# Cross-attention and a low-rank feed-forward: split products replaced by native fp32 in two token halves

**Profiler page.** One profiled execution on the slowest core, in us unless ns is written; L12 is line 12 of the kernel. 1 busy time (PEld: TensorE's weight loads), 2 busy tenths in 40 slices (PEclk: granted clock), 3 DMA queues, 4 the chain that ended last, 5 costly groups with the idle time before them and its releaser, 6 DMA issues.

```text
span 114.8 us, 2431 instructions; the slowest of 8 cores (108.7 to 114.8 us)
## 1 busy us (share of the span) xinstructions
PE 93.9 (82%) x759; PEld 77.9 (68%) x759; DVE 86.0 (75%) x143; ACT 59.0 (51%) x103; POOL 62.2 (54%) x61
## 2 busy tenths in 40 slices
PE   3956999658999299939999379989799999967980
PEld 3946993427885277828888279777689987746950
DVE  0665337999699943899859999995747999997191
ACT  5041239306399448994668523942099855560200
POOL 6652704782883040677178473349918999990000
PEclk9996569996799958999599975599999999998599
DMA  3899989992000000000000000000000000000027
GB/s 53 202 294 295 298 242 360 291 283 114 0 3 0 0 0 0 6 3 0 6 0 0 6 0 3 6 0 0 0 0 0 3 6 0 0 0 0 0 90 275
DMA packets 3267, 8.14 MB, mean 71 GB/s; under 512 B 491, under 2 KB 568, under 8 KB 3000
## 3 DMA queue, kind: packets, MB, share of 16 engines
q1 hardware_dynamic: 3256, 8.00, 23.2%
HBM read 6.95 MB, written 1.05 MB: 70 GB/s over the span
## 4 chain that ended last, share of the span: by engine, by line
PE 41%; DVE 22%; issue 21%; ACT 5%; DMA 5%; SPq 2%; DVEq 1%; ACTq 0%
DMA wk_raw<-in_Wk 5%; PE bank L400 5%; PE bank L348 4%; DVE wq L907 4%; PE bank L354 4%; DVE xt L907 4%; PE bank L330 4%; PE bank L275 3%; DVE xt L687 3%; PE bank L311 2%; PE bank L297 2%; PE bank L317 2%; PE bank L268 2%; PE bank L512 2%; PE bank L312 2%
## 5 line engine op out<-in xcount | busy, mean ns | idle before, releaser
L923 POOL TENSOR_TENSOR pw<-pt,pw 77x512 f16<-77x512 f32 x8 | 10.1, 1263 | 15.6 <-ACT pw L647 15.6
L642 ACT ACTIVATE pt<-bank 77x512 f32<-77x512 f32 x16 | 9.5, 591 | 10.0 <-PE bank L317 9.8
L330 PE MATMUL bank<-vs,pw 77*128 77x33 bf16 x320 | 11.0, 182 | 4.3 <-DVE pw L721 4.3
L330 PEld LDWEIGHTS bank<-vs,pw 77*128 77x128 f16 x320 | 9.6, 100 | 4.7 <-issue 4.6
L678 ACT ACTIVATE pt<-bank,vec 128x512 f32<-128x512 f32 x16 | 10.8, 703 | 2.7 <-DVE wq L687 1.3
L696 DVE TENSOR_REDUCE mneg<-bank 128x4 fp32r<-128x308 f32 x16 | 7.0, 472 | 5.9 <-PE bank L297 5.9
L494 PE MATMUL bank<-mid,v 128*128 128x512 f32 (+1 forms) x40 | 10.1, 354 | 0.2 <-DVE mid L896 0.2
L317 PEld LDWEIGHTS bank<-ident_r,mneg 128*77 128x77 f32 x64 | 7.8, 166 | 3.4 <-issue 1.3
L721 DVE TENSOR_TENSOR pw<-pt,pw 77x512 f16<-77x512 f32 (+1 forms) x9 | 8.1, 898 | 0.9
L267 PE MATMUL bank<-xt,wq 128*128 128x512 f32 x16 | 7.7, 478 | 1.1 <-DVE xt L798 1.1
L923 POOL TENSOR_TENSOR wq<-x,wq 128x512 fp32r<-128x512 f32 x4 | 5.7, 1441 | 5.1 <-DVE wq L812 4.2
(11 more groups left out here) (123 smaller groups left out, 264.7 us busy)
## 6 DMA issues: line engine op xcount, KB each, us to landing
xs<-in_x SPq DMA_DIRECT2D x4, 256.0 KB, 3.9
x<-in_Wq SPq DMA_DIRECT2D x4, 256.0 KB, 11.7
xn<-in_V SPq DMA_DIRECT2D x1, 1024.0 KB, 8.7
u_raw<-in_U SPq DMA_DIRECT2D x1, 1024.0 KB, 10.8
out<-x SPq DMA_DIRECT2D x4, 256.0 KB, 2.2
wk_raw<-in_Wk SPq DMA_DIRECT2D x3, 256.0 KB, 6.2
wv_raw<-in_Wv SPq DMA_DIRECT2D x1, 768.0 KB, 11.6
row_all<-in_rows SPq DMA_DIRECT2D x1, 512.0 KB, 12.5
```

The costliest lines, as they stand in the source:

```text
L330: mm = pe.matmul(o, w[a], vs[:, h, b, :], start=(n == 0), stop=(n == len(terms) - 1))
L642: act.activation(pt[0:N, h % 4, :], src, ACT.Exp).then_inc(exp_done, 1)
L923: pool.tensor_tensor(o, a, hi, ALU.subtract).then_inc(done, 1)
```

**Timings so far.**

| what | value |
|---|---|
| median of 3 runs | 115.41 us (115.04 to 117.25) |
| span of the profiled execution (its own time, slowest of 8 cores) | 114.8 us (cores: 108.7 to 114.8) |
| mean granted TensorE clock of that core | 0.881 of full speed |
| TensorE busy | 93.9 us (82%), 759 instructions |
| VectorE busy | 86.0 us (75%), 143 instructions |
| GpSimd busy | 62.2 us (54%), 61 instructions |
| ScalarE busy | 59.0 us (51%), 103 instructions |
| read from memory | 6.95 MB |

**Reference program.**

```python
h  = layer_norm(layernorm(x), norm_g, norm_b)          # x: 512 tokens x 512 per core
c  = layer_norm(ctx_768, tnorm_g, tnorm_b)             # 77 keys x 384
q, k, v = h @ Wq + bq, c @ Wk + bk, c @ Wv + bv        # 16 heads of 32
x  = x + softmax(q k^T / sqrt(32)) v                   # per head
P  = layernorm(x) @ U1                                 # 512 -> 128
H  = gelu(P @ V1 + b1)                                 # 128 -> 2048
out = x + (H @ U2) @ V2 + b2                           # 2048 -> 128 -> 512
```

**Modification.** All splits go: each product is taken once, in native fp32 (the shift by the maxima, from `ident_r`, stays fp32r). The tokens go through in two halves of 256, whose stages are interleaved in TensorE's order. Key weights are loaded ahead of x and projected first, the values after the first scores. Two heads share one exponent over 512 columns. The second normalisation is applied while x is turned, by a product with a diagonal of its factors. The softmax weights are written once, in fp32. In the diff, "..." marks what is left out.

```diff
+            sp.dma_start(vec[:], vecs).then_inc(vec_in, DMA)
+            for c in range(LC):
+                sp.dma_start(wk[:, c, :], Wk[:, c, :]).then_inc(wk_in[c], DMA)
+            for t in range(2):
                 sp.dma_start(xs[:, t, :], x[P * t:P * (t + 1), :]).then_inc(x_in[t], DMA)
+            for g in range(G):
+                sp.dma_start(wq[:, g, :], Wq[g]).then_inc(wq_in[g], DMA)
+            for t in range(2, TT):
+                sp.dma_start(xs[:, t, :], x[P * t:P * (t + 1), :]).then_inc(x_in[t], DMA)
+            sp.dma_start(wv[:], Wv).then_inc(wv_in, DMA)
+            sp.dma_start(row_v[:], rows[:, 0:D].to_broadcast([N, D])).then_inc(rowv_in, DMA)
+            sp.dma_start(u1[:], U1).then_inc(u1_in, DMA)
+            sp.dma_start(v1[:], V1).then_inc(v1_in, DMA)
+            sp.dma_start(u2[:], U2).then_inc(u2_in, DMA)
+            sp.dma_start(v2[:], V2).then_inc(v2_in, DMA)
+            sp.dma_start(row_o[:], rows[:, D:2 * D].to_broadcast([P, D])).then_inc(rowo_in, DMA)
...
-                    pe.matmul(o[:], w[0], xt[:, 0, c, :], start=(c == 0), stop=False)
-                    pe.matmul(o[:], w[1], xt[:, 0, c, :], start=False, stop=False)
...
+                for i, c in enumerate((0, 2, 1, 3)):
+                    mm = pe.matmul(o[:, 0:TH], wq[:, g, P * c:P * (c + 1)], xt[:, c, half_cols(half)],
+                                   start=(i == 0), stop=(i == DC - 1))
+                mm.then_inc(q_full, 1)
...
+                    pe.matmul(max_bank[s % 2][:, 0:J * N], q[:, g, P * t:P * (t + 1)], kbd[:, g, :],
+                              start=True, stop=True).then_inc(max_full, 1)
...
+                for i in range(2):
+                    j = 2 * (pair % 2) + i
+                    hd = 2 * pair + i
+                    pe.matmul(o[0:N, TH * i:TH * (i + 1)], kbd[:, g, N * j:N * (j + 1)], q[:, g, half_cols(half)],
+                              start=True, stop=False)
+                    for k in range(2):
+                        at = TH * i + P * k
+                        mm = pe.matmul(o[0:N, at:at + P], mneg[:, 2 * half + k, hd:hd + 1].to_broadcast([P, N]),
+                                       ident_r[:], start=False, stop=(k == 1))
...
+            def weights_values(half, heads):
+                for hd in heads:
+                    hh, i = divmod(hd, HH)
+                    if hd % 2 == 0:
+                        pe.wait_ge(exp_done, PAIRS * half + hd // 2 + 1)
...
+                    for k in range(2):
+                        mm = pe.matmul(pv_bank[half][hh][k][:, VW * i:VW * (i + 1)],
+                                       w[:, half, hd, P * k:P * (k + 1)], vs[:, hd, :], start=True, stop=True)
...
+                for b in range(2):
+                    for k in range(2):
+                        t = 2 * half + k
+                        pe.wait_ge(dg_done, t + 1)
+                        for c in (2 * b, 2 * b + 1):
+                            at = TH * (c % 2) + P * k
+                            mm = pe.matmul(back_bank[half][b][:, at:at + P], x1[:, t, P * c:P * (c + 1)], dg[:, t, :],
+                                           start=True, stop=True)
...
+            def hidden(half, f):
+                n = FC * half + f
+                if f == 0:
+                    pe.wait_ge(mid_done, half + 1)
+                if n == 0:
+                    pe.wait_ge(v1_in, DMA)
+                    pe.wait_ge(x1t_dve, 1)
+                if n == 1:
+                    pe.wait_ge(exp_done, 2 * PAIRS)
+                if n >= RING:
+                    pe.wait_ge(gelu_done, n + 1 - RING)
+                pe.matmul(h_bank[n % RING][:, 0:TH], v1[:, P * f:P * (f + 1)], mid[:, half_cols(half)],
+                          start=True, stop=True).then_inc(h_full, 1)
+            def down2(half, f):
+                n = FC * half + f
+                pe.wait_ge(gelu_done, n + 1)
+                if n == 0:
+                    pe.wait_ge(u2_in, DMA)
+                pe.matmul(u2_bank[half][:, 0:TH], u2[:, f, :], h[:, f, :], start=(f == 0),
+                          stop=(f == FC - 1)).then_inc(h_used, 1)
...
+            warm_up(6)
+            keys()
+            turn(0)
+            turn(1)
+            project_q(0, 0)
+            project_q(0, 1)
+            max_pass(0, 0)
+            project_q(0, 2)
+            max_pass(0, 1)
+            scores(0, 0)
+            project_q(0, 3)
+            scores(0, 1)
+            max_pass(0, 2)
+            scores(0, 2)
+            scores(0, 3)
+            turn(2)
+            max_pass(0, 3)
+            scores(0, 4)
+            turn(3)
+            scores(0, 5)
+            values()
+            scores(0, 6)
+            project_q(1, 0)
+            scores(0, 7)
+            project_q(1, 1)
+            max_pass(1, 0)
+            project_q(1, 2)
+            max_pass(1, 1)
+            project_q(1, 3)
+            mean_u1()
+            max_pass(1, 2)
+            scores(1, 0)
+            weights_values(0, range(0, 4))
+            max_pass(1, 3)
+            scores(1, 1)
+            weights_values(0, range(4, 8))
+            scores(1, 2)
+            weights_values(0, range(8, 12))
+            scores(1, 3)
+            weights_values(0, range(12, 16))
+            for pair in range(4, PAIRS):
+                scores(1, pair)
+                weights_values(1, range(2 * pair - 8, 2 * pair - 6))
+            turn_back(0)
+            weights_values(1, range(8, 12))
+            down1(0)
+            weights_values(1, range(12, 16))
+            for f in range(RING):
+                hidden(0, f)
+            for f in range(FC):
+                down2(0, f)
+                if f == 7:
+                    turn_back(1)
+                if f == 10:
+                    down1(1)
+                if f + RING < FC:
+                    hidden(0, f + RING)
+                else:
+                    hidden(1, f + RING - FC)
+            for f in range(FC):
+                down2(1, f)
+                if f == 3:
+                    up2(0)
+                if f + RING < FC:
+                    hidden(1, f + RING)
+            up2(1)
...
+            def exponent(half, pair):
+                n = PAIRS * half + pair
+                act.wait_ge(sc_full, n + 1)
+                act.activation(w[:, half, 2 * pair:2 * pair + 2, :].rearrange("n a t -> n (a t)"),
+                               sc_bank[n % 2][0:N, :], ACT.Exp).then_inc(exp_done, 1)
...
+            def gelu(half, f):
+                n = FC * half + f
+                act.wait_ge(h_full, n + 1)
+                if half:
+                    act.wait_ge(h_used, f + 1)
+                act.activation(h[:, f, :], h_bank[n % RING][:, 0:TH], ACT.Gelu_apprx_tanh,
+                               bias=col["b1"][:, f:f + 1]).then_inc(gelu_done, 1)
...
+            def attended(half, hh):
+                n = 2 * (2 * half + hh)
...
+                for k in range(2):
+                    t = 2 * half + k
+                    dve.wait_ge(div_done, n + k + 1)
+                    dve.tensor_tensor(x1[:, t, cols], xs[:, t, cols], yt[:, t, :], ALU.add).then_inc(x1_done, 1)
+                for k in range(2):
+                    t = 2 * half + k
+                    dve.wait_ge(x1_done, n + k + 1)
+                    dve.bn_stats(st2[:, t, hh, :], x1[:, t, cols]).then_inc(st2_done, 1)
...
+            def diagonal(half):
+                dve.wait_ge(ln2_rstd, half + 1)
+                for t in (2 * half, 2 * half + 1):
+                    dve.tensor_scalar(dg[:, t, :], ident[:], rs2[:, t:t + 1], None, ALU.mult).then_inc(dg_done, 1)
...
+            shift1(0)
+            stats1(1)
+            normalise(1)
+            dve.wait_ge(k_full, 1)
+            dve.wait_ge(bks_done, 1)
+            dve.scalar_tensor_tensor(out=kf[:], in0=key_bank[:, 0:G * N].rearrange("p (g n) -> p g n", g=G), scalar=SCALE,
+                                     in1=bks[:].unsqueeze(2).to_broadcast([P, G, N]), op0=ALU.mult,
+                                     op1=ALU.add).then_inc(kf_done, 1)
+            turned(0)
```

More of the change, by code:

```diff
@@ L212, in x1_piece @@
[L212 to L223, removed]
+        pv_full = sem("pv_full"); rinv_done = sem("rinv_done"); div_done = sem("div_done")
+        x1_done = sem("x1_done"); st2_done = sem("st2_done"); ln2_step = sem("ln2_step")
@@ L381, in warm_up, with turn @@
-            def warm_up(n, o=key_bank):
-                for _ in range(n):
-                    pe.matmul(o[:, 0:P], ident[:], ident[:], start=True, stop=True)
+            def warm_up(n):
+                for _ in range(n):
+                    pe.matmul(key_bank[:, 0:P], ident[:], ident[:], start=True, stop=True)
+            def turn(t):
+                half, i = divmod(t, 2)
+                if t % 2:
+                    pe.wait_ge(norm_dve, half + 1)
+                else:
+                    pe.wait_ge(norm_act, half + 1)
+                if t == 2:
+                    pe.wait_ge(ct_done, LC)
```

(248 more changed lines are left out.)

825 lines of the change are left out of this document (134 added, 691 removed).

**Predicted.** Bound by TensorE together with a late start: first query product at about 13 us, 100 us of products after it (113), 3.5 for last sum and store, some 2 for waits and lower clock; predicted 118 us, range 112 to 125.

**After the run.** Change in run time: +6.9%.

The changed kernel takes 122.57 us (median of 4 runs, 122.12 to 123.27); the kernel before took 115.98 beside it (the three runs of the table above and one more). The ratio is 1.069, with a 95% interval of 1.056 to 1.081: slower.

A forecast was written before the change was run, and what follows sets the result against it.

The forecast's parts named there:

- TensorE pays: TensorE's products: native fp32 costs it more; 102 us of products counted, 100 of them after the first query product.
- the sum: Whole kernel: first query product about 13 us, 100 of products to 113, 3.5 for the end, some 2 for waits and low clock.
- A split triple costs about as much as one native product: TensorE products of 512 columns: three split products at 0.31 us each take 0.94, one native fp32 product 0.92.
- The other two comparisons of this step: Attention on TensorE: unsplit score maxima double (16 take 8.9 us); weights times values take 14 us against 11.0 before.
- The start at 13 us: Start: key weights ahead of x and values put off bring the first query product to about 13 us, 6.5 earlier.
- The end: After the last product: the last sum and store add 3.5 us.
- The other side: Whole kernel: fp32 records overlap better, nothing waits, 0.43 us per 256 columns, end at 111 us; faster by over 2%: chance 0.24.

**Why the prediction was right on the side and in its range, and 4.6 us short.**

**The main cause.** Without the splits nothing holds TensorE up: from 15.18 us to 114.80 it works without a gap (99.60 of 99.62 us). So the end is set by the price of its products, and native fp32 is dearer than each set of products that was put back. Taken back one at a time, with zeros or copies for the rests, the row maxima brought the kernel from 122.57 to 116.21 us, weights times values to 116.11, and hidden and second down to 117.80; maxima, scores, weights times values, hidden and second down together brought it to 102.81 and 104.48. So these native products cost some 19 us; without that price the new order, free of the splits' work, beat the kernel before by 12 to 13 us, and with it the kernel is slower by 6.6. How much of those 12 to 13 us comes from the order and how much from the work of splitting that is left out, no run separates. The Trainium skill, "FP8 and Floating Point Precision", section "TensorE Precision Notes", counts four passes through the array for a true fp32 product; the trace agrees with 0.43 us for 256 columns, four times 256 columns at 2.4 GHz, where one fp32r product takes 0.12.

**TensorE pays: right.** The prediction counted 100 us of products after the first query product, and 2 for waits and low clock. Measured are 102.2, from 15.18 to 117.42 us. That the sum is met is in part luck: some 5 of them are waits and low clock (3.3 at half clock in the first eight query products, 0.9 at a clock of 0.81 near the end, 0.7 of waiting), so the products at the full clock are some 97. With the low clock in them the terms come out near: the 128 products of 256 columns are 60.5 us of the chain (59 predicted; shares 14.3, 12.2, 11.9 and 11.8% of 120.6), the maxima 8.4 (8.9), weights times values 13.9 (14).

**"A split triple costs about as much as one native product": wrong.** This step took busy time, 0.31 us for each of 24 split products of 512 columns. All 24 ran at the full clock, in pairs; a pair's records end 0.62 us after its start, but the next line's product starts after 0.46, and busy time counts the overlap to the pair. From start to start they follow each other at 0.23 us, so three take 0.70 and a native one 0.87. With hidden and second down taken back to three split products, the time fell by 4.8 us. The other two comparisons of this step were too mild in the same way: the score maxima, said to double, went from 0.14 to 0.52 us each, and weights times values, said to go from 11.0 to 14 us, went from 8.3 at the full clock (16 heads of 0.52) to 13.9. The sum did not hang on this step, since it counted native products, but the reason did: the native products cost TensorE more in this stage as well. The stage came out even all the same (29.5 us before, 29.3 after): before, six split products of a chunk took TensorE 1.41 us at the full clock, but VectorE handed on a chunk only every 1.57, and the granted clock was 0.64 in the last 4.7 us.

**The start at 13 us: mis-sized.** The first query product ran at 15.18 us, 4.5 earlier than before; 13 would have been 6.7 earlier (the prediction wrote 6.5). TensorE waited three times for x (0.99, 1.00 and 0.59 us): x comes behind the key weights, and its statistics and normalisation run over three engines. After these waits the granted clock was half, and the first eight query products took 6.74 us; with idle products put into the waits they took 3.69. That loss of 3 us was hidden in the sum, because the other products of 256 columns took 0.43 us where 0.46 was counted (128 times 0.03 is 3.8).

**The end.** After the last product 3.2 us are left (3.5 predicted). But the sum added stretches of the span and was given as a time: the profiled run's own time is 122.12 us for a span of 120.6, 1.5 more. So 2.2 for the start, 1.5 for span against time, 0.2 for the products and 0.45 between that run and the median, less 0.3 for the end, are the 4.1 us between the sum (118.5) and 122.57.

**The other side.** That fp32 might overlap better and end at 111 us: half of it happened. The products took 0.43 us and TensorE waited for nothing between the first query product and its wait of 0.68 us before the last ones, but the first query product came 2.2 us late, eight of them ran at half clock, and with no waits left to remove the end is the sum of the products.

**What to carry to other kernels.**

Before an engine's helpers are relieved, price the work of the engine that will then set the end, at the full clock and from start to start: the busy time of a group counts ends under which the next group's products have already begun, and here it made the old way look dearer than it is (0.31 us for a split product that takes 0.23). Three reduced-precision products were cheaper than one native fp32 one (0.36 against 0.43 us for 256 columns), two and one far cheaper. Perhaps a simpler schedule keeps its gain if only the products whose rests cost the helpers most go native; no run tried that with real splits. What was run are the maxima alone as single fp32r products, which need rounded factors but no rests: worth 6.4 us, enough to come level with the kernel before, not to beat it.

**What the runs showed of the hardware that was not expected.**

- The granted clock fell to half while TensorE was busy without a gap. With scores and maxima in fp32r it fell on five of the eight cores of the profiled run, in the stretch of cheap scores and native products of 33 columns, in which the weight loads were busy 4.97 of 5.00 us, stayed at 0.50 for up to 41 us, and cost up to 20 us a core. It rose again after 37 to 41 us among the hidden layer's native products of 256 columns on three cores, and after 17 us at the end of turning x back (16 instructions of 128 columns) on two. With the same scores, but weights times values in half precision and hidden and second down in fp32r, the mean clocks of all cores stayed at 0.95 or above in both executions. With the maxima alone in fp32r they stayed there in nine of ten; in the tenth two cores had 0.72 and 0.71. What decides it was not tried further.
- A native product of 33 columns takes 0.22 us (16 instructions in 1.76), as long as its two weight loads of 128 columns, and a half-precision one 0.025 (40 in 1.01). The Trainium skill, "TensorE: Matmul & The Clock Gate", section "Weight-path perf modes — Fast Weight Load (FWL) and DoubleRow", says that the fast weight load does not apply to fp32; the trace fits that, with a factor of 4 for each instruction (0.11 against 0.025), but no run shows that this load is the reason.
- There is a granted clock between the two levels of 1.2 and 2.4 GHz, 0.81: near the end of the changed kernel's profiled run cores 4 to 7 had it for some 5 us, among the second half's hidden and second-down products and with no wait before them; cores 0 to 3 ran the same products at the full clock. A native product of 256 columns took 0.53 us there instead of 0.43.
